# Third block's attention scores as four products of 32 rows, one spread of its keys, and a new order of the stages

**Profiler page.** One profiled execution on the slowest core, in us unless ns is written; L12 is line 12 of the kernel. 1 busy time (PEld: TensorE's weight loads), 2 busy tenths in 40 slices (PEclk: granted clock), 3 DMA queues, 4 the chain that ended last, 5 costly groups with the idle time before them and its releaser, 6 DMA issues.

```text
span 125.2 us, 2491 instructions; the slowest of 8 cores (123.3 to 125.2 us)
## 1 busy us (share of the span) xinstructions
PE 111.2 (89%) x841; PEld 95.0 (76%) x841; DVE 87.1 (70%) x357; ACT 64.9 (52%) x241; POOL 37.0 (30%) x66
## 2 busy tenths in 40 slices
PE   6689999999999999987794999999999995989770
PEld 4359789899999999986463665889999872679550
DVE  1360487599473856577999579964999999854652
ACT  4032799783217405544572379963333139975420
POOL 5530042032106937114800214450100015541130
PEclk9995999999999999999999999999999999999999
DMA  3799999991000000000000000000000000000001
GB/s 103 113 298 327 310 309 323 352 328 54 5 0 0 0 0 5 0 0 0 3 8 0 0 0 0 3 0 5 0 0 0 5 3 0 0 0 0 0 0 42
DMA packets 2388, 8.12 MB, mean 65 GB/s; under 512 B 507, under 2 KB 1224, under 8 KB 1992
## 3 DMA queue, kind: packets, MB, share of 16 engines
q1 hardware_dynamic: 2232, 7.77, 20.0%
q10 hardware_dynamic: 144, 0.20, 0.6%
HBM read 7.84 MB, written 0.13 MB: 64 GB/s over the span
## 4 chain that ended last, share of the span: by engine, by line
PE 49%; DVE 23%; ACT 12%; issue 7%; POOL 4%; DMA 3%; POOLq 0%; ACTq 0%; DVEq 0%
PE psum_S L426 18%; PE psum_O L426 16%; ACT pr L1023 7%; PE psum_T L426 5%; PE psum_T L434 5%; DMA pack_base<-in_w_base 3%; POOL rstd L1171 2%; PE psum_X L426 2%; ACT pr L1015 2%; DVE x L1436 2%; DVE th L1666 2%; DVE mx L1462 2%; DVE hT L1679 2%; PE psum_X L560 2%; DVE stat L1394 1%
## 5 line engine op out<-in xcount | busy, mean ns | idle before, releaser
L1171 POOL TENSOR_TENSOR rstd<-ve,half 128x1 f32<-128x1 f32 x16 | 9.1, 568 | 50.5 <-DVE ve L1402 50.5
L1189 POOL TENSOR_TENSOR pr<-pr,ri 128x308 f32<-128x308 f32 x18 | 12.8, 715 | 25.4 <-DVE ri L1488 25.2
L1462 DVE TENSOR_REDUCE mx<-psum_S 128x4 f32<-128x308 f32 x24 | 11.0, 471 | 8.1 <-PE psum_S L426 8.0
L426 PE MATMUL psum_S<-xT,pack_top 128*128 128x128 f32 x120 | 16.3, 279 | 0.0
L426 PE MATMUL psum_O<-B,pT 128*128 128x128 f32 (+1 forms) x120 | 16.0, 277 | 0.0
L426 PEld LDWEIGHTS psum_O<-B,pT 128*128 128x128 f32 (+1 forms) x120 | 14.7, 192 | 0.1
L426 PEld LDWEIGHTS psum_S<-xT,pack_top 128*128 128x128 f32 x120 | 14.7, 192 | 0.0
L1031 ACT ACTIVATE pT<-psum_T 128x512 f32<-128x512 f32 (+1 forms) x18 | 9.5, 549 | 5.5 <-PE psum_T L434 5.5
L426 PE MATMUL psum_S<-A,xT 128*128 128x308 f32 x32 | 10.5, 429 | 1.7 <-ACT xT L1004 0.9
L1023 ACT ACTIVATE pr<-psum_S,mx 128x77 f32<-128x77 f32 x32 | 10.1, 348 | 1.1 <-DVE mx L1462 1.1
L434 PE MATMUL psum_T<-pack_base,pr 128*128 128x128 f32 (+1 forms) x60 | 9.3, 279 | 0.8 <-ACT pT L1031 0.4
(11 more groups left out here) (271 smaller groups left out, 265.1 us busy)
## 6 DMA issues: line engine op xcount, KB each, us to landing
pack_top<-in_w_top SPq DMA_DIRECT2D x1, 1736.0 KB, 21.9
pack_top<-in_w_top SPq DMA_DIRECT2D x1, 1116.0 KB, 13.0
pack_top1b<-in_w_top1b SPq DMA_DIRECT2D x1, 1024.0 KB, 15.7
...
```

Source lines behind the costliest of these rows:

```text
L426: return pe.matmul(out, stationary, moving, start=start, stop=stop, skip_group_check=True)
L1171: inc(pool.tensor_tensor(rstd[:, t:t + 1], ve[:, t:t + 1], half[:, :], ALU.pow), "rstd_ready")
L1189: inc(pool.tensor_tensor(p, p, inv, ALU.mult), f"normed_{k}_pool")
L1462: last = dve.tensor_reduce(mx[:, t, heads], s, AX.X, ALU.max, negate=True)
```

**Starting point.**

| | before |
|---|---|
| time, median of 3 | 127.2 us (126.93 to 128.24) |
| profiled execution, its own time | 128.1 us |
| its span on the slowest core / on all cores | 125.2 us / 123.3 to 125.2 us |
| TensorE busy | 111.2 us (89%) |
| VectorE busy | 87.1 us (70%) |
| ScalarE busy | 64.9 us (52%) |
| GpSimd busy | 37.0 us (30%) |
| chain that ended last | PE 49%, DVE 23%, ACT 12%, issue 7%, POOL 4%, DMA 3% |

**Reference program.**

```python
def _L2_xattn_ref(x, y, Wq, bq, Wk, bk, Wv, bv, Wo, bo):      # 16 heads of 8
    Q = einsum('bxd,hde->bhxe', x, Wq) + bq[None, :, None, :]
    K = einsum('byd,hde->bhye', y, Wk) + bk[None, :, None, :]
    V = einsum('byd,hde->bhye', y, Wv) + bv[None, :, None, :]
    scores = einsum('bhxe,bhye->bhxy', Q, K) / sqrt(8)
    ctx = einsum('bhxy,bhye->bhxe', softmax(scores), V)
    return concat_heads(ctx) @ Wo + bo
...
x = x + tanh(g_xattn[0]) * _L0_xattn_ref(_layernorm(x), ctx, mask, ...)   # A0
x = x + tanh(g_ffn[0]) * _L0_ffn_ref(_layernorm(x), ...)                  # F0, experts, top 1
x = x + tanh(g_xattn[1]) * _L1_xattn_ref(_layernorm(x), ctx)              # A1
x = x + tanh(g_ffn[1]) * _L1_ffn_ref(_layernorm(x), ...)                  # F1, ternary weights
x = x + tanh(g_xattn[2]) * _L2_xattn_ref(_layernorm(x), ctx, ...)         # A2
x = x + tanh(g_ffn[2]) * _L2_ffn_ref(_layernorm(x), ...)                  # F2, routed experts
x = x + tanh(g_xattn[3]) * _L3_xattn_ref(_layernorm(x), ctx, ctx, ...)    # A3
x = x + tanh(g_ffn[3]) * _L3_ffn_ref(_layernorm(x), ...)                  # F3
```

**Patch.** In A2 quarter q of the scores is now a product over the 32 rows of `qT` that hold its four heads, with rows 32q to 32q+31 of the array, of the four-head copy of the keys. The spread keys are 4 x 77 columns wide instead of 16 x 77, made by one GpSimd operation of 128 x 308 instead of four. ORDER is a new list throughout, with the same stages but for those of the spread; WARM is as it was. Parts of ORDER that bear on the head, on the spread keys and on A2:

```diff
-cT g.picks d.cstats d.cstats d.cstats g.ctx d.ctx d.centre A0.stats:0 v0 A0.stats:0 A0.stats:1 c.cT A0.stats:0
-A0.stats:1 A0.rstd:0 A0.stats:1 A0.xT:0 A0.rstd:1 A0.norm:0 d.masks k0 A0.norm:1 A0.cxT:0 d.masks c.k0 A0.xT:1 a0 a1
...
-g.k2q0 F0.r2:0 F0.r1:0 F0.logits:1 c.temp d.t0 F0.r2:0 F0.o0:0 g.k2q1 F0.scale:0 F0.r3:0 F0.o1:0 g.units F0.o1:0
-F0.scale:0 F0.pick:1 F0.r3:0 F0.o2:0 F0.pick:1 g.k2q2 F0.o2:0 d.t2 F0.exp:1 F0.o3:0 g.v2q2 F0.pick:1 F0.o3:0 F0.h1:1
...
-g.simn F0.pickT:1 F0.h0:1 F0.cpick:1 F0.h3:1 g.v2q3 d.simn F0.k2:1 F0.k1:1 d.t1 g.k2q3 F0.r2:1 F0.k3:1 F0.k0:1 F0.r3:1
...
-A2.s0:0 c.w3b A2.stats:1 A2.rstd:1 A2.s1:0 A2.m0:0 A2.s3:0 A2.norm:1 A2.e0:0 A2.m1:0 A2.xT:1 A2.s2:0 A2.m3:0 A2.cxT:1
-A2.e0:0 A2.m1:0 A2.q:1 A2.m3:0 A2.e1:0 A2.s0:1 A2.m2:0 A2.cq:1 A2.i0:0 A2.e3:0 A2.i1:0 A2.n0:0 A2.e2:0 A2.i3:0 A2.s3:1
-A2.i1:0 A2.e2:0 A2.m0:1 A2.n1:0 A2.s1:1 A2.i3:0 A2.e0:1 A2.i2:0 A2.n3:0 A2.pa:0 A2.n2:0 A2.e0:1 A2.m1:1 A2.s2:1
...
+cT d.cstats d.cstats d.cstats g.ctx A0.stats:0 d.ctx A0.stats:0 A0.stats:1 A0.stats:0 A0.stats:1 v0 A0.rstd:0
+A0.stats:1 c.cT A0.rstd:1 A0.norm:0 A0.xT:0 A0.norm:1 d.masks k0 d.masks A0.cxT:0 d.masks c.k0 A0.xT:1 a0 a1 c.a0 a2
...
+A0.oa:1 F0.norm:0 A0.pc:1 A0.oa:1 A0.cc:1 v2 F0.xT:0 A0.ob:1 c.v2 F0.cxT:0 A0.ob:1 g.v2q0 A0.oc:1 g.picks ctc F0.h2:0
...
+A2.norm:0 A2.xT:0 F1.chT:1 F1.out:1 A2.cxT:0 c.f3q2 A2.q:0 F1.res:1 c.f3q3 w3b A2.cq:0 A2.stats:1 A2.stats:1 A2.s0:0
+c.w3b A2.s2:0 A2.stats:1 A2.s3:0 A2.rstd:1 A2.s1:0 A2.m0:0 A2.norm:1 A2.e0:0 A2.m1:0 A2.xT:1 A2.m3:0 A2.cxT:1 A2.e0:0
+A2.m1:0 A2.q:1 A2.m3:0 A2.e1:0 A2.s0:1 A2.m2:0 A2.cq:1 A2.e3:0 A2.i0:0 A2.i1:0 A2.n0:0 A2.s3:1 A2.e2:0 A2.s1:1 A2.i3:0
+A2.i1:0 A2.e2:0 A2.m0:1 A2.n1:0 A2.i3:0 A2.m3:1 A2.e0:1 A2.i2:0 A2.pa:0 A2.n3:0 A2.n2:0 A2.e0:1 A2.m1:1 A2.s2:1
...
@@ -166,7 +166,7 @@
     MAXIMA |= counted(*(f"{k}.m{q}" for q in range(QUARTERS) if q not in SUBTRACTED[k]))
     EXPS |= counted(*(f"{k}.e{q}" for q in SUBTRACTED[k]))
 SPREAD = {}
-for k in ("k2", "v2", "k3"):
+for k in ("v2", "k3"):
     SPREAD |= counted(*(f"g.{k}q{q}" for q in range(QUARTERS)))
 INVERSES, NORMED_POOL, NORMED_VECTOR = {}, {}, {}
 for k in SUBTRACTED:
@@ -195,7 +195,7 @@
              ("part_expert", P, E2), ("w1", P, E0 * H0)],
     "top1b": [("w2", P, HCH * D)],
     "tern": [("wt", P, 3 * FB)],
-    "att23": [("in_head", P, H), ("wq2", P, D), ("wk2", P, D), ("wv2", P, D), ("b2qkv", P, 3), ("wo2", P, D), ("bo2", P, D),
+    "att23": [("in_head", P, H), ("in_quarter", P, HB), ("wq2", P, D), ("wk2", P, D), ("wv2", P, D), ("b2qkv", P, 3), ("wo2", P, D), ("bo2", P, D),
               ("wq3T", P, D), ("wk3", P, D), ("wo3", P, D)],
     "top4": [("wg", P, E2), ("w13", P, 2 * C2 * P), ("w2s", P, C2 * D)],
     "low": [("desc3", P, NL3), ("w3", P, F3_COLS), ("wp", P, D), ("bp", 1, PROJ), ("bp_col", P, 1),
@@ -268,7 +268,7 @@
         B0 = sb("B0", [P, NCH, D])
 
         kept = {k: sb(k, [P, CTX]) for k in ("k2", "v2", "k3")}
-        spread = {k: sb("heads_" + k, [P, H, CTX]) for k in kept}
+        spread = {k: sb("heads_" + k, [P, HB if k == "k2" else H, CTX]) for k in kept}
         A3 = sb("A3", [D, HC])
         B23 = {k: sb("B" + k[1], [P, NCH, D]) for k in ("A2", "A3")}
 
@@ -577,9 +577,9 @@
                 elif k == "A2":
                     drained("A2.q", t)
                     free(stage, t)
-                    wait("spread_k2", SPREAD[f"g.k2q{q}", None])
-                    last = mm(bank.tile[:, 0:SB], qT[:, t, :],
-                              spread["k2"][:, q * HB:(q + 1) * HB, :].rearrange("p h c -> p (h c)"))
+                    wait("spread_k2")
+                    rows = slice(q * HB * DH, (q + 1) * HB * DH)
+                    last = mm(bank.tile[:, 0:SB], qT[rows, t, :], spread["k2"][rows, :, :].rearrange("p h c -> p (h c)"))
                 else:
                     drained("A3.xT", t)
                     free(stage, t)
@@ -1203,6 +1203,12 @@
                 pool.tensor_copy(spread2[:, :, :], W["part_expert"].unsqueeze(2).broadcast_to([P, E2, F2W]))\
                     .then_inc(s_spread2, 1)
 
+            def spread_quarters():
+
+                drained("k2")
+                inc(pool.tensor_tensor(spread["k2"][:, :, :], kept["k2"][:, :].unsqueeze(1).broadcast_to([P, HB, CTX]),
+                                       W["in_quarter"].unsqueeze(2).broadcast_to([P, HB, CTX]), ALU.mult), "spread_k2")
+
             def spread_heads(k, q):
 
                 drained(k)
@@ -1223,8 +1229,9 @@
             pool.wait_ge(loaded["base"], 16)
             stages = {k + ".rstd": partial(row_rstd, k) for k in BLOCKS}
             stages |= {f"{k}.n{q}": partial(normalise, k, q) for k in ("A0", "A2", "A3") for q in NORMED_BY_POOL}
-            stages |= {f"g.{k}q{q}": partial(spread_heads, k, q) for k in kept for q in range(QUARTERS)}
-            run(stages | {"g.ident": low_identity, "g.ctx": ctx_rstd, "g.simn": sim_norms,
+            stages |= {f"g.{k}q{q}": partial(spread_heads, k, q) for k in ("v2", "k3") for q in range(QUARTERS)}
+            run(stages | {"g.k2": spread_quarters,
+                          "g.ident": low_identity, "g.ctx": ctx_rstd, "g.simn": sim_norms,
                           "F3.rn": f3_norm, "g.picks": picks, "g.units": units})
 
         @block.vector
@@ -1801,6 +1808,7 @@
     g = {}
 
     g["ident"] = np.eye(P)
+    g["in_quarter"] = np.arange(P)[:, None] // DH % HB == np.arange(HB)
     g["in_head"] = np.arange(P)[:, None] // DH == np.arange(H)
     g["part_expert"] = _rows(np.arange(PARTS * E2)[:, None] % E2 == np.arange(E2))
     g["desc0"] = _columns(np.arange(E0, 0, -1))
```

More of the change, by code:

```diff
@@ L85 @@
 ORDER = """
-cT g.picks d.cstats d.cstats d.cstats g.ctx d.ctx d.centre A0.stats:0 v0 A0.stats:0 A0.stats:1 c.cT A0.stats:0
-A0.stats:1 A0.rstd:0 A0.stats:1 A0.xT:0 A0.rstd:1 A0.norm:0 d.masks k0 A0.norm:1 A0.cxT:0 d.masks c.k0 A0.xT:1 a0 a1
-c.a0 a2 c.a1 a3 c.a2 A0.s0:0 c.a3 A0.cxT:1 A0.s1:0 A0.m0:0 d.masks A0.s3:0 A0.e0:0 A0.m1:0 d.masks A0.s2:0 A0.e0:0
-A0.m1:0 c.v0 A0.gate:0 A0.m2:0 A0.e1:0 A0.gate:0 A0.m3:0 A0.e2:0 A0.s0:1 A0.i0:0 A0.i1:0 A0.n0:0 A0.e2:0 A0.m3:0
-A0.s1:1 A0.i1:0 c.tanh A0.m0:1 A0.e3:0 A0.n1:0 A0.up:0 A0.m1:1 A0.e0:1 b2 A0.m1:1 A0.tanh:0 A0.up:0 A0.e0:1 b1
@@ L101 @@
-F0.scale:0 F0.pick:1 F0.r3:0 F0.o2:0 F0.pick:1 g.k2q2 F0.o2:0 d.t2 F0.exp:1 F0.o3:0 g.v2q2 F0.pick:1 F0.o3:0 F0.h1:1
-F0.res:0 F0.h2:1 d.t0 d.wq3 F0.h1:1 F0.pick:1 A1.stats:0 F0.h3:1 F0.scale:1 A1.stats:0 simnorm F0.h2:1 d.simd F0.h0:1
-g.simn F0.pickT:1 F0.h0:1 F0.cpick:1 F0.h3:1 g.v2q3 d.simn F0.k2:1 F0.k1:1 d.t1 g.k2q3 F0.r2:1 F0.k3:1 F0.k0:1 F0.r3:1
-A1.xT:0 w2a F0.r0:1 F0.r3:1 F0.r0:1 w2a A1.stats:0 F0.r1:1 A1.rstd:0 F0.out:1 c.w2a F0.o0:1 F0.r1:1 F0.o0:1 F0.r2:1
-d.biases F0.o1:1 A1.cxT:0 F0.o1:1 A1.s:0 F0.o2:1 A1.max:0 F0.scale:1 F0.o2:1 A1.max:0 d.simn d.simn A1.exp:0 F0.o3:1
@@ L116 @@
-A2.e0:0 A2.m1:0 A2.q:1 A2.m3:0 A2.e1:0 A2.s0:1 A2.m2:0 A2.cq:1 A2.i0:0 A2.e3:0 A2.i1:0 A2.n0:0 A2.e2:0 A2.i3:0 A2.s3:1
-A2.i1:0 A2.e2:0 A2.m0:1 A2.n1:0 A2.s1:1 A2.i3:0 A2.e0:1 A2.i2:0 A2.n3:0 A2.pa:0 A2.n2:0 A2.e0:1 A2.m1:1 A2.s2:1
-A2.m1:1 A2.ca:0 A2.pb:0 A2.m3:1 A2.e1:1 A2.pc:0 A2.i0:1 A2.m3:1 A2.cb:0 A2.out:0 A2.n0:1 A2.m2:1 A2.cc:0 A2.out:0
-A2.e3:1 A2.i1:1 A2.ob:0 A2.e2:1 A2.i1:1 A2.i3:1 A2.ob:0 A2.n1:1 A2.e2:1 A2.oc:0 A2.i3:1 A2.n3:1 A2.pa:1 A2.i2:1
-A2.res:0 A2.n2:1 A2.pb:1 F2.stats:0 A2.ca:1 F2.stats:0 F2.stats:0 F2.rstd:0 A2.pc:1 A2.cb:1 A2.out:1 F2.norm:0 A2.cc:1
@@ L121 @@
[L121 to L140, removed]
@@ L141 @@
-F3.scale:1 F3.res:1
+cT d.cstats d.cstats d.cstats g.ctx A0.stats:0 d.ctx A0.stats:0 A0.stats:1 A0.stats:0 A0.stats:1 v0 A0.rstd:0
+A0.stats:1 c.cT A0.rstd:1 A0.norm:0 A0.xT:0 A0.norm:1 d.masks k0 d.masks A0.cxT:0 d.masks c.k0 A0.xT:1 a0 a1 c.a0 a2
+c.a1 a3 c.a2 A0.s0:0 c.a3 A0.cxT:1 A0.s1:0 A0.m0:0 d.masks A0.s3:0 A0.e0:0 A0.m1:0 A0.gate:0 c.v0 A0.m1:0 A0.e0:0
+A0.s2:0 A0.m3:0 A0.e1:0 A0.gate:0 A0.m2:0 A0.s0:1 A0.i1:0 A0.tanh:0 A0.m3:0 A0.up:0 A0.e2:0 A0.i1:0 A0.i0:0 A0.s1:1
+A0.m0:1 A0.n0:0 A0.e2:0 A0.silu:0 A0.up:0 A0.e0:1 A0.n1:0 A0.i2:0 A0.m1:1 b3 A0.e0:1 A0.n2:0 A0.m1:1 b2 A0.silu:0
@@ new lines @@
+A0.e3:0 A0.pa:0 c.b3 b1 A0.i3:0 c.b2 A0.ca:0 A0.i3:0 b0 A0.n3:0 c.b1 A0.s3:1 c.b0 A0.e1:1 A0.pb:0 A0.m3:1 bTa A0.cb:0
+A0.m3:1 A0.s2:1 A0.i0:1 c.bTa bTb A0.m2:1 A0.gate:1 A0.i1:1 c.bTb A0.gate:1 d.wsum A0.out:0 A0.tanh:1 d.wsum A0.up:1
+A0.e2:1 A0.i1:1 A0.up:1 A0.silu:1 A0.n1:1 A0.e2:1 A0.out:0 A0.silu:1 A0.n0:1 bTc A0.oa:0 c.bTc d.wsum g.ident A0.oa:0
+A0.e3:1 c.tanh A0.pc:0 A0.i3:1 wmean A0.ob:0 A0.cc:0 A0.i3:1 A0.i2:1 d.wmean A0.ob:0 d.centre A0.n2:1 d.wmean A0.oc:0
+A0.n3:1 A0.pa:1 A0.res:0 A0.pb:1 F0.stats:0 A0.ca:1 A0.out:1 F0.stats:0 d.wq3 A0.cb:1 F0.stats:0 A0.out:1 F0.rstd:0
@@ new lines @@
+A0.oa:1 F0.norm:0 A0.pc:1 A0.oa:1 A0.cc:1 v2 F0.xT:0 A0.ob:1 c.v2 F0.cxT:0 A0.ob:1 g.v2q0 A0.oc:1 g.picks ctc F0.h2:0
+A0.res:1 c.ctc d.t1 F0.h1:0 g.v2q1 k2 F0.stats:1 F0.logits:0 F0.h0:0 g.units F0.pick:0 F0.pick:0 F0.h1:0 F0.pick:0
```

(44 more changed lines are left out.)

**Effect.** Change in run time: +1.4%.

| | before | after |
|---|---|---|
| time, median | 127.06 us (126.69 to 128.24, 4 runs) | 129.12 us (128.84 to 129.85, 4 runs) |
| ratio to before, 95% interval | | 1.0145 (1.0109 to 1.0182) |
| span, slowest core / all cores | 125.2 / 123.3 to 125.2 us | 127.1 / 124.0 to 127.1 us |
| mean granted TensorE clock, cores | 0.978 to 0.995 | 0.950 to 0.973 |
| first product of the query fold, median of cores | 9.8 us | 8.6 us |

The kernel became slower, by 1.5%.

A forecast was written before the change was run, and what follows sets the result against it. Maxima and exponentials on VectorE and ScalarE were taken to set the third attention's pace, and TensorE to bound F2. The sum was 127.2 - 0.5 - 0.4 - 0.2 = 126.1 us, 8 times in 10 between 124.6 and 127.8.

The forecast's parts named there:

- the strongest way to the other side: Third attention: TensorE, idle longer or on 32 rows alone, loses the clock; 1.5 us back, near 128.0 us; over 1% slower 0.14.
- the term of 0.5 us: Third attention: four 32-row products overlap, so neighbouring TensorE work can move up; 0.5 us gained, 0 without overlap.
- the term of 0.4 us: Head: pick_row's cast moves from ahead of the context's reciprocal root; up to 1.04 us, counted 0.4 as query fold needs weights.
- the term of 0.2 us: Rest of the new order: may give or take half a microsecond, counted as 0.2 us gained.
- the term of 0: F0: the three GpSimd operations saved lie off the path, counted as 0.

**Why the prediction was wrong.**

The prediction said 126.1 us, a gain of nearly 1%; the kernel took 129.12 us, 1.5% more than before. The direction was wrong, and what it had named as the strongest way to the other side, the loss of TensorE's clock in the third attention, happened.

**The cause.** The score products of the third attention use 32 of the array's 128 rows, and with them TensorE lost its full clock. The granted clock stood at 0.50 (1.2 GHz) for 6.8 to 10.2 us of that block on all eight cores, and the block took 15.3 to 16.8 us instead of 13.1. In the same new order, full-height products brought the time back to 0.998 of before, and the narrow ones with nineteen extra full-height bf16 products among them to 0.9958; the narrow products alone, in the old order, gave 1.0211. Against the 1.0145 of the changed kernel, the clock is worth 1.7 to 1.9%, or 2.1 to 2.4 us.

**The step that failed: the clock.** The prediction put its loss in the third attention at nothing in the sum and kept it as a side risk, with 0.14 for any slowdown over 1%. Its size there, 1.5 us, was also too small, beside the measured 2.1 to 2.4 us. The prediction shows no working for it and points only at the head, where half the clock stood within a fold of 3.49 us (2.33 us after the change, at the full clock); and 126.1 and 1.5 make 127.6 us, so that its 128.0 us needs the 0.5 us of the overlap to be lost as well. The better reading was at hand: the kernel before spends extra bf16 products in that block, which suggests that its clock needed support, and the change takes a third of TensorE's busy time out of the block's first 3.3 us (3.17 to 2.12 us) while turning part of the rest narrow. The loss is also longer than in the head (6.8 to 10.2 us at the lower clock, against 3.4 us), and the block's transposes and value products then run at half speed: they, not VectorE and ScalarE, become the chain.

**What of the clock is due to idle time and what to height.** The prediction named both. With extra products of the same number, place and length added to the changed kernel, 128-row ones kept the clock (TensorE busy 2.93 of the block's first 3.30 us, time 126.92 us) and 32-row ones lost it on every core (2.92 us busy, 130.5 us). And in the old order full-height score products cut to 77 columns, with only 2.53 us busy, kept it on seven cores of eight, where the narrow ones, with 2.79 us, kept it on one. So busy time does not sort these runs, and height sorts all but one core of each of the last two. Idle time has a part as well, as one core lost the clock with full-height products alone. How large its part is in the changed kernel, where TensorE was busy for only 2.00 us on seven cores, is not shown: no readable trace has full-height products with as much emptied time. The Trainium skill, TensorE: Matmul & The Clock Gate, section "What's actually happening", says that a monitor sets the clock by how busy the engine has been recently. The traces agree in that TensorE's work ahead of the stretch decided, and show that busy time as the profile counts it is not the whole measure here (2.93 and 2.92 us, then clocks of 1.00 and 0.51).

**The products overlap, but save nothing: the term of 0.5 us.** The overlap was right for the first tile: four narrow products took 0.80 us, where three full ones took 1.82. It was partial over the block: the prediction put all eight at 1.8 us instead of 4.9, and at the full clock they took 3.15 us, as two of the second tile's four ran apart from the others (0.78 us each, as long as four together). The Trainium skill, TensorEngine Tiling (Array Packing), Key Properties, says that different tiles can run in parallel, and the traces agree (0.80 us for four, 0.78 for one). The saving was not there: on the one core that ran the narrow products in the old order at full clock throughout the block, the block took 13.3 us, against 13.1 with full ones, so the term was 0 or slightly negative. The first maxima begin 0.82 us after the first product, against 0.83 us before. The same page of the Trainium skill, under PSUM Bottleneck, warns that tiling speeds up TensorE but not the emptying of PSUM; the trace agrees, with these 0.82 us. TensorE's freed time did not reach the next blocks either: with the narrow products and the clock held, every core took 39.3 us (39.30 to 39.35) from the end of F2's first gate product to its own end, as the fastest cores did before (39.32).

**The head: the term of 0.4 us.** Right in mechanism and too small at the place itself: without the cast ahead of it, the context's root began 0.9 us sooner (3.9 instead of 4.9 us, median of the cores) and the query fold 1.2 us sooner. At the third attention 0.9 us was left. 0.5 to 0.8 us of it is then eaten inside that block in the new order: at full clock the block takes 13.6 us (narrow products and extra ones) or 13.9 us (full-height products), against 13.1 in the old order.

**The rest of the order: the term of 0.2 us.** Together with the head the prediction gave it 0.6 us. The new order with full-height products, at the full clock in the third attention, measured 0.998 of before (0.9951 to 1.0009), 0.3 us of 127.57 and not clear of none. In its profile four cores had a stretch at 0.50 ahead of that block, between 57 and 70 us, where no core had one before; what that costs is not measured.

**The key spread: the term of 0.** Not tested by itself. No experiment points to a cost or a gain from the three GpSimd operations that are gone.
